# Running window sums kept in PSUM through ScalarE copies, and one edge tile of eight split into a rounded part and a rest

### What does this kernel compute?

```python
x1 = x_nodes[src].reshape(-1, 16, 32)
x2 = x_edges.reshape(-1, 16, 32)
i1, i2, i3 = path_indices.T                  # 64 paths
contrib = path_coeffs[None, :, None] * x1[:, i1, :] * x2[:, i2, :]
edge_out = zeros((n_edges, 16, 32)).at[:, i3, :].add(contrib)
out = zeros((n_nodes, 512)).at[dst].add(edge_out.reshape(-1, 512))
x = layernorm(x + out)
```

### What was edited?

The running sum of a window and chunk is kept in a PSUM bank while TensorE adds to it. ScalarE copies it from SUM into the bank ahead of a chunk (`seed`) and back into SUM behind it (`store`); the clearing product and VectorE's addition are gone. The first window of a group has one set of four banks and the second window the other set. For tile 0 of each group ScalarE writes a copy of PR rounded to float32r (`HI`), GpSimd subtracts it from PR into `LO`, and TensorE adds two float32r products in place of the float32 one, last in the window. GpSimd's gathers of the next group are spread between its subtractions: two ahead of the group's first, three behind each of the first two. The one-hots are made in two halves of four tiles, since SQ is half as large; `bits` shares memory with `present`. At the end VectorE waits for ScalarE's stores.

```diff
         S = sb("S", [P, 2, 2, G, P])
-        SQ = sb("SQ", [P, G, P], BF16)
+        SQ = sb("SQ", [P, G // 2, P], BF16)
+        HI = sb("HI", [P, 2, CW], F32R)
+        LO = sb("LO", [P, CW], F32R)
...
-        bits = sb("bits", [1, NG, NT + 1], I32)
+        bits = keep["present"][:, :, :].rearrange("p w k -> p (w k)").bitcast(I32)[:, 0:NG * (NT + 1)].rearrange("p (g w) -> p g w", g=NG)
...
                 pool.wait_ge(products_ready, (g + 1) * NC)
                 nc.gpsimd.tensor_copy(IDX[0:EP, half, :], keep["src"][:, bass.ds(g * G, G)]).then_inc(idx_ready, 1)
                 pool.wait_ge(idx_ready, g + 1)
                 pool.sem_inc(waited_p, 1)
-                for j in range(G):
+            def gather(half, tiles):
+                for j in tiles:
                     nc.gpsimd.indirect_dma_start(out=X1[0:EP, half, j, :], out_offset=None, in_=dram["x_mid"],
                                                  in_offset=bass.IndirectOffsetOnAxis(ap=IDX[0:EP, half, j:j + 1], axis=0)).then_inc(x1_loaded[half], 16)
-            gather(0, 0)
+            def group(g, half, following):
+                if following:
+                    indices(g + 1, 1 - half)
+                    gather(1 - half, range(0, 2))
+                for c in range(NC):
+                    pool.wait_ge(chunk_done, g * NC + c + 2)
+                    pool.wait_ge(high_ready, g * NC + c + 1)
+                    nc.gpsimd.tensor_tensor(LO[0:EP, :], PR[0:EP, c % 2, 0, :], HI[0:EP, c % 2, :].bitcast(F32), ALU.subtract).then_inc(low_ready, 1)
+                    if following and c < 2:
+                        gather(1 - half, range(2 + 3 * c, 5 + 3 * c))
+            indices(0, 0)
+            gather(0, range(G))
...
-            gather(1, 1)
             nc.gpsimd.memset(SUM[:, ZA:NT, :], 0.0).then_inc(sum_zeroed, 1)
-            with pool.Fori(1, NG // 2) as turn:
+            with pool.Fori(0, NG // 2 - 1) as turn:
                 for half in range(2):
-                    gather(turn * 2 + half, half)
+                    group(turn * 2 + half, half, True)
+            group(NG - 2, 0, True)
+            group(NG - 1, 1, False)
...
-                    if c < 2 and half == 0:
-                        with dve.If(turn > 0):
-                            add_sums(c + 2)
-                    else:
-                        if c == 2 and half == 0:
-                            with dve.If(turn < 1):
-                                dve.wait_ge(sum_zeroed, 3)
-                                dve.sem_inc(waited_v, 1)
-                        add_sums((c + 2) % NC)
+                    dve.wait_ge(chunk_done, g * NC + c + 1)
+                    dve.sem_inc(waited_v, 1)
                     if c == 0:
...
-            combine(0, 0, PC // 2)
-            add_sums(2)
-            combine(0, PC // 2, PC)
-            combine(1, 0, PC)
-            add_sums(3)
-            combine(2, 0, PC)
-            combine(3, 0, PC)
+            for c in range(NC):
+                dve.wait_ge(stored, (NG - 1) * NC + c + 1)
+                combine(c, 0, PC)
...
+            def onehot(g, w, slot, which):
+                for part in range(2):
+                    at = act.snap(made, min_val=0, max_val=2 * PAIRS)
+                    tiles = slice(part * (G // 2), (part + 1) * (G // 2))
+                    for j in range(G // 2):
+                        ins = nc.scalar.activation(SQ[0:EP, j, :], iota_w[0:EP, bass.ds(w * P, P)], ACT.Square, bias=negdst[0:EP, bass.ds(g * G + tiles.start + j, 1)])
+                    ins.then_inc(squares, 1)
+                    act.wait_ge(squares, at + 1)
+                    act.sem_inc(waited_a, 1)
+                    last = nc.scalar.activation(S[0:EP, slot, which, tiles, :].bitcast(F32R), SQ[0:EP, :, :], ACT.Relu, bias=1.0, scale=-1.0)
+                    last.then_inc(squares_read, 1)
+                    act.wait_ge(squares_read, at + 1)
+                    act.sem_inc(waited_a, 1)
+                    act.reg_add(made, made, 1)
...
             def group_onehots(g, slot):
-                windows_of(act, ahead, g)
-                lo, hi = bounds(act, ahead)
-                onehot(g, lo, slot, 0, first_ready)
+                lo, hi = bounds(act, span[slot])
                 with act.If(hi - lo > 1):
-                    act.reg_add(done, ahead[0], 1)
-                    onehot(g, act.snap(done, min_val=1, max_val=NT - 1), slot, 1, second_ready)
+                    with act.If(hi - lo < 3):
+                        onehot(g, second_of(span[slot]), slot, 1)
+                    act.reg_add(made, made, 0)
+                onehot(g, lo, slot, 0)
+                act.sem_inc(first_ready, 1)
...
+            windows_of(act, span[0], 0)
             group_onehots(0, 0)
+            act.wait_ge(cleared, 1)
+            act.sem_inc(waited_a, 1)
+            def columns(w, c):
+                return SUM[:, bass.ds(w, 1), c * CW:(c + 1) * CW].rearrange("p a n -> p (a n)")
+            def store(k, c, slot):
+                lo, hi = bounds(act, span[slot])
+                act.wait_ge(chunk_done, k + 3)
+                act.sem_inc(waited_a, 1)
+                with act.If(hi - lo > 1):
+                    with act.If(hi - lo < 3):
+                        nc.scalar.copy(columns(second_of(span[slot]), c), other_bank[:, c, :])
+                    act.reg_add(made, made, 0)
+                nc.scalar.copy(columns(lo, c), first_bank[:, c, :]).then_inc(stored, 1)
+                act.wait_ge(stored, k + 1)
+                act.sem_inc(waited_a, 1)
+            def seed(c, slot):
+                lo, hi = bounds(act, span[slot])
+                with act.If(hi - lo > 1):
+                    with act.If(hi - lo < 3):
+                        nc.scalar.copy(other_bank[:, c, :], columns(second_of(span[slot]), c))
+                    act.reg_add(made, made, 0)
+                nc.scalar.copy(first_bank[:, c, :], columns(lo, c)).then_inc(seeded, 1)
...
             def group(g, half, turn):
-                windows_of(act, span, g)
-                lo, hi = bounds(act, span)
                 for c in range(NC):
...
                     act.wait_ge(products_ready, (g + 2) * NC + c + 1)
-                    act.wait_ge(sums_ps, act.snap(before, min_val=0, max_val=PAIRS) + 2)
                     act.sem_inc(waited_a, 1)
-                    if c == 0 and half == 0:
-                        group_onehots(g + 1, 1)
-                    if c == 0 and half == 1:
+                    nc.scalar.copy(HI[0:EP, c % 2, :], PR[0:EP, c % 2, 0, :]).then_inc(high_ready, 1)
+                    if c > 0:
+                        store(g * NC + c - 1, c - 1, half)
+                    elif half:
+                        store(g * NC - 1, NC - 1, 0)
+                        seed(NC - 1, 1)
+                    else:
+                        act.wait_ge(sum_zeroed, 3)
+                        act.sem_inc(waited_a, 1)
+                        with act.If(turn > 0):
+                            store(g * NC - 1, NC - 1, 1)
+                            seed(NC - 1, 0)
+                            act.sem_inc(waited_a, 1)
+                    if half == 0:
+                        if c == 0:
+                            windows_of(act, span[1], g + 1)
+                            group_onehots(g + 1, 1)
+                        else:
+                            seed(c - 1, 1)
+                    else:
                         with act.If(turn < NG // 2 - 1):
-                            act.reg_add(ahead_g, turn * 2, 2)
-                            group_onehots(act.snap(ahead_g, True, min_val=2, max_val=NG - 2), 0)
+                            if c == 0:
+                                act.reg_add(ahead_g, turn * 2, 2)
+                                following = act.snap(ahead_g, True, min_val=2, max_val=NG - 2)
+                                windows_of(act, span[0], following)
+                                group_onehots(following, 0)
+                            else:
+                                seed(c - 1, 0)
...
+                    extra_windows(g, c, half)
...
             groups(act, group)
+            store(NG * NC - 1, NC - 1, 1)
...
-            def window(g, c, w, half, which, flags):
+            def window(g, c, bank, half, which, flags):
                 here = pe.snap(flags, min_val=0, max_val=2 ** G - 1)
-                bank = ps[:, bass.ds((w % 2) * NC + c, 1), :].rearrange("p a n -> p (a n)")
-                nc.tensor.matmul(bank, zero16[0:EP, :], zrow16[0:EP, :], start=True, stop=True)
-                for tiles in (range(0, G // 2), range(G // 2, G)):
-                    with pe.If(here % 2 ** (G // 2) > 0 if tiles[0] == 0 else here >= 2 ** (G // 2)):
+                for tiles in (range(G // 2, G), range(G // 2 - 1, -1, -1)):
+                    with pe.If(here % 2 ** (G // 2) > 0 if 0 in tiles else here >= 2 ** (G // 2)):
                         for j in tiles:
```

(105 more changed lines are left out.)

### What does the profiler show before the change?

How to read it: one execution, slowest core, us unless ns; L and a number is a source line. 1 busy time by engine, 2 the same in 40 slices (tenths; PEclk the granted TensorE clock), 3 DMA queues, 4 the chain that set the end, 5 groups by cost and what they waited for, 6 DMA issues and landing times. The chain is left out here.

```text
span 1715.1 us, 24746 instructions
## 1 busy us (share of the span) xinstructions
PE 1590.3 (93%) x6724; PEld 896.9 (52%) x6725; DVE 864.1 (50%) x2285; ACT 225.1 (13%) x465; POOL 353.8 (21%) x233
## 2 busy tenths in 40 slices
PE   7999999999999999999999927999999999999960
PEld 6988755565466545565466503444444444444420
DVE  7988512101111112101111236888888888888778
ACT  2011001011001111011001120102011221211100
POOL 0000000001001100001001156536354543533200
PEclk8999999999999999999999968999999999999985
DMA  2000101001010011001020033445444453543401
GB/s 65 0 0 0 57 1 56 1 1 57 0 56 1 1 56 55 1 1 57 0 104 1 25 101 103 146 133 157 125 149 135 130 147 108 150 132 106 141 13 60
DMA packets 71995, 112.93 MB, mean 66 GB/s; under 512 B 26955, under 2 KB 27206, under 8 KB 71882
## 3 DMA queue, kind: packets, MB, share of 16 engines
q1 hardware_dynamic: 36042, 70.40, 12.1%
q0 software_dynamic: 35840, 41.15, 8.7%
HBM read 106.18 MB, written 5.18 MB: 65 GB/s over the span
## 5 line engine op out<-in xcount | busy, mean ns | idle before, releaser
L882 PE MATMUL psb<-PR,S 125*128 125x512 f32 x1352 | 603.5, 595 | 1.1 <-issue 0.9
L882 PEld LDWEIGHTS psb<-PR,S 125*128 125x128 f32 x1352 | 255.1, 190 | 276.3 <-issue 273.5
L399 DVE TENSOR_TENSOR BIASED<-ps,BB 128x512 f32<-128x512 f32 x80 | 55.4, 692 | 493.3 <-PE ps L539 493.3
L662 POOL DMA_INDIRECT X<-x_mid,IDX x160 | 287.3, 1796 | 61.0 <-issue 43.7
L206 POOL TENSOR_TENSOR X<-X,GATED 128x512 f32<-128x512 f32 x40 | 50.8, 1270 | 944.4 <-ACT GATED L248 944.4
L744 DVE TENSOR_TENSOR PR<-X 125x256 f32 x640 | 218.2, 422 | 0.0
L744 DVE TENSOR_TENSOR PR<-X,shared_kept 125x256 f32 x640 | 217.9, 423 | 0.0
L491 PE MATMUL ps<-AT,HH 128*128 128x512 f32 (+1 forms) x600 | 208.5, 362 | 5.6 <-DVE large L367 2.9
L491 PE MATMUL ps<-AT,HL 128*128 128x512 f32 (+1 forms) x600 | 204.8, 355 | 0.0
L528 PE MATMUL ps<-W,shared_kept 128*128 128x512 f32 x320 | 140.7, 592 | 0.9 <-DVE shared_kept L378 0.9
L528 PE MATMUL ps<-W,AG 128*128 128x512 f32 x320 | 141.2, 594 | 0.0
(11 more groups left out here) (130 smaller groups left out, 902.9 us busy)
## 6 DMA issues: line engine op xcount, KB each, us to landing
shared_kept<-in_edge_attr SPq DMA_DIRECT2D x10, 2000.0 KB
X<-in_edge_attr SPq DMA_DIRECT2D x10, 2000.0 KB
W<-in_Wl SPq DMA_DIRECT2D x8, 1024.0 KB, 5.1
W<-in_Wr SPq DMA_DIRECT2D x8, 1024.0 KB, 5.4
X<-x_mid,IDX POOLq DMA_INDIRECT x160, 7.0
X<-in_x SPq DMA_DIRECT2D x2, 1024.0 KB, 8.9
BB<-in_bl SPq DMA_DIRECT2D x8, 256.0 KB, 5.9
x_mid<-XT SPq DMA_DIRECT2D x2, 1024.0 KB, 4.2
```

What stands on the lines that cost most here:

```text
L399: nc.vector.tensor_tensor(BIASED[:, t % 2, :], ps[:, t % 2, :], BB[:, l, :], ALU.add).then_inc(dense_read, 1)
L662: nc.gpsimd.indirect_dma_start(out=X1[0:EP, half, j, :], out_offset=None, in_=dram["x_mid"], in_offset=bass.IndirectOffsetOnAxis(ap=IDX[0: ...
L882: nc.tensor.matmul(bank, onehot, PR[0:EP, c % 2, j, :], start=False, stop=True, skip_group_check=True)
```

### How fast was the old version?

| what | value |
|---|---|
| median of three runs | 1719.12 us |
| the profiled execution's own time, and its span | 1717.0 us, 1715.1 us |
| TensorE matmul busy | 1590.3 us, 93% of the span |
| VectorE busy | 864.1 us, 50% |
| ScalarE busy | 225.1 us, 13% |
| GpSimd busy | 353.8 us, 21% |
| TensorE's mean granted clock, as a share of full speed | 0.966 |
| window products (L882), records of 512 columns | 1352, 603.5 us |
| clearing products (L876), closing products (L883) | 116 each, 44.1 and 19.4 us |
| VectorE's additions of banks (L713) | 116, 79.8 us, 688 ns each |
| GpSimd's gathers (L662) | 160, 287.3 us, 1796 ns each |

### Faster or slower?

Change in run time: +1.3%.

The changed kernel takes 1743.2 us (median of four, 1738.47 to 1743.65), 1.0132 times the time before (95% interval 1.0113 to 1.0151): slower by some 24 us. The profiled execution's span went from 1715.1 to 1736.6 us.

A forecast was written before the change was run, and what follows sets the result against it. TensorE sets the pace; removals of 71 us would give 1648 us. With VectorE halted by the subtraction, its 7.2 us chunk exceeds TensorE's 6.5 us, leaving about 29 us gained: 1690 us, range 1650 to 1714.

The forecast's parts named there:

- tile 0: TensorE: two rounded products replace the 0.86 us float32 product, saving 0.40 us in some 82 places, 33 us.
- one-window groups: 44 single-window chunks: gain nothing and lose 4 us, since VectorE's 7.2 us exceeds TensorE's 6.5 us.
- two-window groups: 36 two-window chunks: gain 0.55 us each, 20 us.
- clearing products: TensorE: their removal saves about 0.22 us in each of 113 windows, 25 us.
- the start: Start: wait for GpSimd's memset moves to ScalarE, memset comes earlier; 7.85 us gap and slower second warm-up go, 10 us.
- the tail: End of the kernel: four adds go, 3 us.
- nothing new on the path: Whole kernel: all savings together, 71 us, give 1648 us if no new work comes onto the path.
- VectorE stands still beside the subtraction: VectorE's products: halted during GpSimd's 1.26 us subtraction, chance 0.6; without the mutual wait (0.35), 1655 us.
- The way from the products to TensorE: End of a chunk's products to TensorE: 0.16 us, within a 7.2 us sum of 0.33, 5.45, 1.26 and 0.16.
- has room: ScalarE: copies and one-hots under 60% of a chunk group; a two-window group's one-hots may cost a microsecond or two.
- the gain of two-window chunks: 36 two-window chunks: 0.55 us each, 20 us of the forecast's 29 us.
- the way to slower: VectorE's products hold off the subtraction, tile 0 waits, chunks take 7.6 us, gathers land late: 1730 us; slower 0.09.

### Why was the prediction wrong?

The forecast was 1690 us with a range of 1650 to 1714 and a chance of 0.86 for faster; 1743.2 us was measured.

**The main cause is the split of tile 0.** With the kept sums alone and tile 0 left as a float32 product the kernel took 1689.8 us, 29 us less than before; with the split it took 1743.2 us. So the split cost 53 us. It does so by two costs, both on the way from the products to TensorE: GpSimd's subtraction, which holds up VectorE's products, and ScalarE's rounded copy, which comes late behind the one-hots. With the subtraction made a memset that reads nothing and the one-hots parted, so that neither is there, the kernel took 1679.8 us (the rest of tile 0 is missing there). With the subtraction's cost alone, one-hots parted, it took 1726.3 us, 46 more; with the late copy alone, subtraction a memset, 1722.0 us, 42 more; with both, 63 more. They overlap: a chunk that waits for one does not wait for the other in full.

The forecast's parts against the profiled executions, in us against the kernel before (a closing product ends a window of a chunk; the forecast's first group is counted with the one-window groups):

| stretch | forecast | changed kernel | kept sums alone, no split |
|---|---|---|---|
| up to the fourth closing product | -10 | -5.9 | -8.4 |
| one-window groups | +4 | +29.6 | -4.6 |
| two-window groups | -20 | -0.5 | -11.0 |
| behind the last closing product | -3 | -1.7 | -3.2 |
| sum | -29 | +21.5 | -27.3 |

Of the 29.6 us, 18.8 were lost in the five one-window groups that stand right ahead of a two-window group; with the one-hots parted these five lost 5.5.

Point by point:

- **Removed from TensorE: the clearing products were priced too high, tile 0 rightly.** For the clearing products 25 us were taken, for the start 10 and for the tail 3; with the kept sums alone the profile shows 15.6, 8.4 and 3.2. A one-window group without the split fell by 0.5 us, 28.5 to 28.0, where four times 0.22 us was counted: a gap of up to 0.14 us now stands where the clearing product was. For tile 0, 0.40 us a place was taken, and 0.38 came where nothing delayed a chunk: 6.60 us from one closing product to the next, against 6.98 without the split. But that price could be cashed in few places: the kernel without either cost, at 1679.8 us, was 10 us faster than the one without the split, where 33 were counted. With nothing new on the path 1648 us was forecast; 1679.8 is the nearest to it that was measured.
- **VectorE stands still beside the subtraction: right mechanism, nearly the right size.** 1.26 us a chunk was taken; 6.53 against 5.45 us is 1.08 in a steady chunk, and the mean of all chunks is 0.97. The forecast had the subtraction start on the same semaphore as VectorE's products. More often the rounded copy released it, but so close to the start of the products that they met all the same, in 64 of 80 chunks. The memset that reads nothing left the products at 422 ns a record, the subtraction put them at 475 to 481. The Trainium skill, "SBUF — State Buffer", section "SBUF: two separate sides", says that a VectorE operation with two SBUF inputs contends for the port pair shared with GpSimd only against a GpSimd operation that reads SBUF, and the memset and the subtraction agree with that. By that section of the Trainium skill the one that starts first gets the pair for the whole instruction. The records differ from this in both directions, and here the measurement decides. The 5.67 us subtraction outlasted a dozen products that started 0.34 us apart, so once VectorE runs back to back, GpSimd can wait for the whole run; that happened at full length twice and for 4.0 to 4.1 us twice in 80. And in 12 of 80 chunks a product that was recorded as started 0.6 to 0.9 us ahead of the subtraction still took 2.2 to 2.5 us, to the subtraction's end; whether GpSimd's recorded start is late there, the trace does not tell.
- **The way from the products to TensorE: mis-sized, and the total near by luck.** The forecast put 0.16 us between the products and TensorE; it is 1.0 us (products end 1192.16, first matmul 1193.17). The 0.16 us was that of the clearing product, behind which the branches of a window were hidden: at the third chunk of the first group the first window product began 0.5 us after it. The forecast also added one run of products and its waits up to one chunk, 7.2 us. The loop that binds goes through both PR buffers: TensorE's chunk of 6.8, 0.3, 6.5 and 1.0 us, for two chunks, which is 7.3 us each. The undisturbed groups show 7.27. That turned a loss of 4 us forecast for the one-window chunks into about 7.
- **ScalarE "has room": the step that failed most.** Its busy share is low, but the order of its work puts up to 10 us of one-hots in front of a copy that has one chunk of slack. The forecast allowed a microsecond or two for a two-window group and put nothing of it into the sum. In the profiled execution the second and third chunks ahead of such a group took 8.94 and 9.27 us, and with the one-hots parted 7.50 and 8.08: 2.6 us for each of nine groups. In the medians parting the one-hots gave 17 us, and 42 where the subtraction's cost was gone too. It does not explain the whole miss: with the one-hots parted the kernel still took 1726.3 us, 36 more than the forecast. Of these the clearing products are about 9; the rest was not separated.
- **Added up too kindly.** The terms were priced one by one, and the gain of two-window chunks, 20 us, assumed that nothing but VectorE could delay them. In all nine two-window groups together half a microsecond came.
- **Gathers: mentioned only as the way to slower.** That GpSimd's gathers, now between its subtractions, come late was seen: 7.2 us of VectorE's wait at the second group, 9.2 us in all, and 35 us in the slowest execution of the kernel without the other two costs. How much they cost in time was not isolated.

### What carries over to other kernels?

When a step is given to idle engines, price the way through them in the order of their queues, not by their busy share: a copy that others wait for must not stand behind ten microseconds of work that is due a group later. Moving work from one engine to another closes a chain with more links, and each link's wait (0.3 us here, 1.0 us where branches follow it) counts in a loop that two buffers must cover. And when a change has two parts, price each alone: here one part gave 29 us and the other took 53.

### What did the runs show of the hardware?

- GpSimd's subtraction with SBUF inputs and VectorE's two-input products hold each other up: 16 products 6.53 instead of 5.45 us, or the subtraction 5.67 instead of 1.26. Where the subtraction followed a gather at once in the middle of a run of products, one product took up to 2.5 us instead of 0.42. A GpSimd memset of 1.24 us in the same place costs VectorE nothing.
- Three kernels with the way through ScalarE and GpSimd scattered more from run to run than the kernel before: 1709 to 1734 us with the one-hots parted, 1718 to 1733 with the memset, 1673 to 1692 with both, against 1717 to 1721 before and 1687 to 1691 with the kept sums alone. Two of the three have no subtraction, so the collisions are not the cause; the cause stays open.
- A pair of float32r products behind float32 ones cost what it costs in a stream, where starts are 0.23 us apart: from the start of the last float32 record to the closing product it took 0.90 us, 0.47 more than the 0.43 us of that record. The starts recorded in between (0.03, 0.63 and 0.24 us apart) do not tell this.
- In the 26 chunks of the changed kernel in which VectorE's products were the last thing that TensorE waited for, it took 0.9 to 1.1 us (1.3 in one) from their end to the first window product, with branches in TensorE's queue behind the wait. In the kernel before it took 0.16 us to the clearing product, which stood right behind the wait.
